# A graph network on one core: dense node tiles moved from the gather stages into two attention layers, with one PSUM bank each for sums, rows and transposes

## What was changed

Node steps are left out of every third source step and every fourth destination step. In layers 0 and 1 they run through step 11 and then at two of every seven steps up to the last gather step. Aggregation sums stay in bank 5, rows in bank 6, transposes in bank 7, and the softmax moves to bank 2, a node bank, with waits that keep node and softmax uses of it apart. VectorE's softmax parts that read PSUM move ahead of the logits in their step. The `y_bank` parameter, of which only the value 1 was in use, goes away.

```diff
 def src_nodes(i):
-    return 1
+    return 0 if 0 <= i < NT and i % 3 == 2 else 1
 def dst_nodes(i):
-    return 1
+    return 0 if 0 <= i < NT and i % 4 == 3 else 1
 def layer_nodes(l):
     if l < LAYERS - 1:
-        return list(range(FIRST, 10))
+        return [i for i in range(FIRST, NT) if i < 12 or i % 7 in (3, 6)]
...
         def node_pe(pe, i, u, on, between=None, z_free=None):
...
+                    if z_free is not None:
+                        pe.wait_ge(soft_dve, z_free)
                     nc.tensor.matmul(bank[2][:, :].rearrange("p (j f) -> p j f", j=J), parts[:, :],
                                      bias_rows(LAST_AT, D, J), start=True, stop=False)
...
-        def agg_bank(t):
-            return bank[5] if t % 2 == 0 else bank[1]
-        def row_bank(t):
-            return bank[(6, 0, 2)[t % 3]]
+        def soft_reads(l, i):
+            read = [(GROUP_FIRST[g + 1] - 1 + phase, soft_count(l, g, step, 6))
+                    for g in range(NG) for phase, step in ((3, 1), (5, 3), (8, 5), (9, 6))]
+            done = [n for at, n in read if at <= i]
+            return max(done) if done else None
...
+                    if any(group_of(i, phase) is not None for phase in (3, 5, 8, 9)):
+                        held = max([k for k in nodes_at if k < i], default=None)
+                        if held is not None:
+                            pe.wait_ge(act_x1T, count(0, min(nodes_at[held] - 3, DENSE_TILES - 1)))
...
-                        nc.tensor.transpose(bank[7][0:n, 0:P], logit_c[:, c:c + n], ident[:, :]).then_inc(soft_pe, 1)
+                        nc.tensor.transpose(bank[2][0:n, 0:P], logit_c[:, c:c + n], ident[:, :]).then_inc(soft_pe, 1)
...
                     if fused and on(LAG + 1):
                         t = i - LAG - 1
                         pe.wait_ge(b_v[1], count(b0 * 4, t, 4))
-                        nc.tensor.matmul(row_bank(t)[:, :], wv_s[:, l, :], g1T[:, t % 2, :], start=False, stop=True).then_inc(b_e[1], 1)
+                        nc.tensor.matmul(bank[6][:, :], wv_s[:, l, :], g1T[:, t % 2, :], start=False, stop=True).then_inc(b_e[1], 1)
                     if fused and on(LAG):
                         t = i - LAG
...
-                        if t >= 2:
-                            pe.wait_ge(b_v[1], count(b0 * 4, t - 2, 4))
...
+                        if b0 + t:
+                            pe.wait_ge(b_v[1], count(b0 * 4, t - 1, 4))
                         for j in range(J):
-                            mm = nc.tensor.matmul(agg_bank(t)[:, j * P:(j + 1) * P], hr[:, t % 3, j, :], sel[:, t % 2, j, :],
+                            mm = nc.tensor.matmul(bank[5][:, j * P:(j + 1) * P], hr[:, t % 3, j, :], sel[:, t % 2, j, :],
                                                   start=True, stop=True)
...
                     if fused and on(LAG + 2):
                         t = i - LAG - 2
                         pe.wait_ge(relu_ready, count(b0, t))
+                        if b0 + t:
+                            pe.wait_ge(b_rows, b0 + t)
                         for j in range(J):
-                            mm = nc.tensor.transpose(row_bank(t)[:, j * P:(j + 1) * P], hT[:, t * T + j * P:t * T + (j + 1) * P],
+                            mm = nc.tensor.transpose(bank[7][:, j * P:(j + 1) * P], hT[:, t * T + j * P:t * T + (j + 1) * P],
                                                      ident[:, :])
...
                     if fused and on(LAG):
                         t = i - LAG
-                        if t >= 3:
-                            pe.wait_ge(b_rows, count(b0, t - 3))
...
-                        nc.tensor.matmul(row_bank(t)[:, :], ws_s[:, l, :], hT[:, t * T:(t + 1) * T], start=True, stop=False)
-                    if l and i == FIRST:
-                        pe.wait_ge(b_rows, b0 - 1)
-                    node_pe(pe, *node)
+                        if b0 + t:
+                            pe.wait_ge(relu_ready, b0 + t)
+                        nc.tensor.matmul(bank[6][:, :], ws_s[:, l, :], hT[:, t * T:(t + 1) * T], start=True, stop=False)
+                    node_pe(pe, *node, z_free=soft_reads(l, i))
```

More of the change, by code:

```diff
@@ L349, in node_store, with node_pe @@
                 sp.dma_start(rows_of(out, node_row(t)), ob[:, k]).then_inc(o_out[k], 16)
-        def node_pe(pe, i, u, on, y_bank=1):
+        def node_pe(pe, i, u, on, between=None, z_free=None):
             if on(0):
@@ L367, in h3 @@
                     if on(7) and not on(4):
-                        pe.wait_ge(dve_node, step_at(i - 1, Z_STEP if y_bank == 1 else 2))
+                        pe.wait_ge(dve_node, step_at(i - 1, Z_STEP))
+                    if z_free is not None:
+                        pe.wait_ge(soft_dve, z_free)
                     nc.tensor.matmul(bank[2][:, :].rearrange("p (j f) -> p j f", j=J), parts[:, :],
@@ L379, in y @@
                     pe.wait_ge(act_xT, count(0, t))
-                    if on(6) and y_bank == 1:
+                    if on(6):
                         pe.wait_ge(act_h2T, count(0, i - 6))
@@ L384, in y @@
                     for j in range(J):
-                        mm = nc.tensor.matmul(bank[y_bank][:, j * P:(j + 1) * P], xT[:, k, j * P:(j + 1) * P], w2a_s[:, :],
+                        mm = nc.tensor.matmul(bank[1][:, j * P:(j + 1) * P], xT[:, k, j * P:(j + 1) * P], w2a_s[:, :],
                                               start=True, stop=True)
                     mm.then_inc(pe_y, 1)
-            for part in (h3, y) if y_bank == 1 else (y, h3):
-                part()
+            h3()
+            y()
+            if between is not None:
+                between()
             if on(4):
@@ L401, in node_pe @@
                 if on(6):
-                    pe.wait_ge(dve_node, step_at(i, Z_STEP if y_bank == 1 else 2))
+                    pe.wait_ge(dve_node, step_at(i, Z_STEP))
                 elif on(4):
@@ L411, in node_pe @@
                 pe.wait_ge(dve_node, step_at(min(i, DENSE_TILES) if isinstance(i, int) else i, Y_STEP))
-                if on(6) and (y_bank != 1 or not on(1)):
+                if on(6) and not on(1):
                     pe.wait_ge(act_h2T, count(0, t - 1))
@@ L496, in had_sums, with node_zy @@
             return on(2) or on(7)
-        def node_zy(dve, i, u, on, y_bank=1):
+        def node_zy(dve, i, u, on):
             if not (has_sums(on) or had_sums(on)):
@@ L516, in y @@
                     dve.wait_ge(pe_y, count(0, i - 1))
-                    nc.vector.scalar_tensor_tensor(yb[:, (u - 1) % 2], bank[y_bank][:, :].rearrange("p (j f) -> p j f", j=J), 0.0,
+                    nc.vector.scalar_tensor_tensor(yb[:, (u - 1) % 2], bank[1][:, :].rearrange("p (j f) -> p j f", j=J), 0.0,
                                                    xr[:, (u - 1) % 4], ALU.max, ALU.add).then_inc(dve_node, 1)
@@ L520, in y @@
                     passed(dve, dve_node, n)
-            for n, part in enumerate((z, y) if y_bank == 1 else (y, z)):
-                part(at + n)
+            z(at)
+            y(at + 1)
         def node_inv(dve, i, u, on):
@@ L685, in out_steps @@
             assert n >= DENSE_TILES + 10
-        def agg_bank(t):
-            return bank[5] if t % 2 == 0 else bank[1]
-        def row_bank(t):
-            return bank[(6, 0, 2)[t % 3]]
-        def nodes_done(l):
-            return LAYER_NODES[l] + len(layer_nodes(l)) - 1
+        def soft_reads(l, i):
[3 more added lines that the diff above has]
+            return max(done) if done else None
         def soft_count(l, g, step, steps):
@@ L1167, in _, with layer_step @@
                 b0 = l * NT
-                def layer_step(i, on, node, l=l, b0=b0):
+                nodes_at = {i: LAYER_NODES[l] + n for n, i in enumerate(layer_nodes(l))}
+                def layer_step(i, on, node, l=l, b0=b0, nodes_at=nodes_at):
                     fused = l < LAYERS - 1
@@ L1190, in layer_step @@
                         for k, (lane, e) in enumerate(((lane_m, 0), (lane_m, P - 1), (lane_z, 0), (lane_z, P - 1))):
-                            mm = nc.tensor.matmul(bank[7][0:1, P + k * GC:P + k * GC + n], lane[:, e:e + 1], ident[:, 0:n],
+                            mm = nc.tensor.matmul(bank[2][0:1, P + k * GC:P + k * GC + n], lane[:, e:e + 1], ident[:, 0:n],
                                                   start=True, stop=True)
@@ L1198, in layer_step @@
                         for k in range(2):
-                            nc.tensor.matmul(bank[7][0:n, 3 * P + k:3 * P + k + 1], row_fac[0:1, k, 0:n], one[0:1, 0:1],
+                            nc.tensor.matmul(bank[2][0:n, 3 * P + k:3 * P + k + 1], row_fac[0:1, k, 0:n], one[0:1, 0:1],
                                              start=True, stop=True)
-                        nc.tensor.matmul(bank[7][:, 3 * P + 2:3 * P + 3], one[0:1, :], row_w[0:1, 0:1],
+                        nc.tensor.matmul(bank[2][:, 3 * P + 2:3 * P + 3], one[0:1, :], row_w[0:1, 0:1],
```

(61 more changed lines are left out.)

## What the kernel has to compute

```python
# x: (100000, 128); src, dst: (25000,); edge_attr_3: (25000, 3)
m = jax.nn.relu(concat([x[src], edge_attr_3]) @ W1.T + b1)
x = layernorm(x + jax.nn.relu(concat([x, segment_sum(m, dst)]) @ W2.T))
h = x
for l in range(3):
    q, k, v = h @ Wq[l] + bq[l], h @ Wk[l] + bk[l], h @ Wv[l] + bv[l]
    logits = sum(q[dst] * k[src], -1) / sqrt(128)
    e = exp(logits - segment_max(logits, dst)[dst])
    alpha = e / max(segment_sum(e, dst)[dst], 1e-16)
    h_new = segment_sum(alpha[:, None] * v[src], dst) + h @ Ws[l] + bs[l]
    h = relu(h_new) if l < 2 else h_new
out = layernorm(x + h)
```

## Where the time went without the edit

| what | value |
|---|---|
| time, median of 3 (lowest to highest) | 2507.64 us (2503.69 to 2508.34) |
| profiled execution, its own time | 2504.75 us |
| span of the profile | 2502.9 us |
| TensorE matmuls busy | 2122.0 us (85%) |
| VectorE busy | 1985.1 us (79%) |
| ScalarE busy | 1691.9 us (68%) |
| GpSimd busy | 1330.4 us (53%) |
| mean DMA rate | 169 GB/s |

### Its profile

How to read it: one execution, slowest core, us unless ns; L and a number is a source line. 1 busy time by engine, 2 the same in 40 slices (tenths; PEclk the granted TensorE clock), 3 DMA queues, 4 the chain that set the end, 5 groups by cost and what they waited for, 6 DMA issues and landing times. The chain is left out here.

```text
span 2502.9 us, 52169 instructions
## 1 busy us (share of the span) xinstructions
PE 2122.0 (85%) x14280; PEld 1689.7 (68%) x14280; DVE 1985.1 (79%) x9884; ACT 1691.9 (68%) x3948; POOL 1330.4 (53%) x1381
## 2 busy tenths in 40 slices
PE   5688888888999999998989989889998788589871
PEld 4566777667778888886667666766656666477771
DVE  6656666666699999998978887877878798699982
ACT  2467677776788999997745567545576565378872
POOL 2444444444316666661477732677615666236776
PEclk9889999999999999999979999899999899799996
DMA  7565566655556666653458875588855455455661
GB/s 108 107 154 162 161 173 174 169 163 161 174 159 175 188 187 184 188 175 106 132 166 243 238 210 153 167 224 238 232 166 159 145 166 153 107 168 180 189 199 52
DMA packets 563583, 422.63 MB, mean 169 GB/s; under 512 B 82484, under 2 KB 490464, under 8 KB 563295
## 3 DMA queue, kind: packets, MB, share of 16 engines
q1 hardware_dynamic: 518959, 330.25, 45.8%
q0 software_dynamic: 43904, 88.44, 13.8%
q10 hardware_dynamic: 432, 0.60, 0.2%
HBM read 225.91 MB, written 194.74 MB: 168 GB/s over the span
## 5 line engine op out<-in xcount | busy, mean ns | idle before, releaser
L980 POOL DMA_INDIRECT er<-u,slot_rows x588 | 565.6, 962 | 444.0 <-issue 314.5
L974 POOL DMA_INDIRECT found_rows<-table_d,chunk_i x196 | 194.5, 992 | 385.2 <-DVE chunk_i L1540 340.7
L456 ACT ACTIVATE ob<-zb,fbias,ri 128x128 f32<-128x128 f32 x784 | 320.7, 482 | 2.5 <-DMA out_rows<-ob 2.5
L1027 POOL DMA_INDIRECT out_rows<-hT,logit_c x196 | 196.3, 1001 | 146.1 <-issue 143.0
L980 POOL DMA_INDIRECT er<-in_x,dst_all x196 | 186.3, 950 | 119.9 <-issue 99.9
L727 DVE SCALAR_TENSOR_TENSOR g1T<-bseg,g1T,bank 128x128 f32<-128x128 uint8 x567 | 196.2, 346 | 47.2 <-PE bank L1233 21.7
L548 DVE TENSOR_SCALAR x<-yb,mv,ri 128x128 f32<-128x128 f32 x784 | 230.1, 360 | 0.0
L372 PEld LDWEIGHTS bank<-ws_s,h2T 128*128 128x128 f32 x1568 | 217.3, 201 | 9.4
L980 POOL DMA_INDIRECT er<-in_x,src_all x196 | 185.2, 945 | 68.0 <-issue 59.4
L372 PE MATMUL bank<-ws_s,h2T 128*128 128x128 f32 x1568 | 216.8, 283 | 0.0
L385 PE MATMUL bank<-w2a_s,xT 128*128 128x128 f32 x1568 | 214.8, 282 | 0.7 <-DVE ri L529 0.7
(11 more groups left out here) (251 smaller groups left out, 5571.5 us busy)
## 6 DMA issues: line engine op xcount, KB each, us to landing
xr<-in_x SPq DMA_DIRECT2D x196, 256.0 KB
u<-e SPq DMA_DIRECT2D x196, 256.0 KB
out_rows<-ob SPq DMA_DIRECT2D x196, 256.0 KB
hs_d<-er SPq DMA_DIRECT2D x147, 256.0 KB, 2.8
u<-r SPq DMA_DIRECT2D x98, 256.0 KB, 3.1
hr<-hs_d SPq DMA_DIRECT2D x98, 256.0 KB
bseg<-seg_d SPq DMA_DIRECT2D x147, 128.0 KB
msg_d<-mrow SPq DMA_DIRECT2D x49, 256.0 KB, 2.6
```

What stands on the lines that cost most here:

```text
L456: op = nc.scalar.activation(ob[:, k, j, :], zb[:, u % 4, j, :], ACT.Identity, scale=ri[:, u % 4, 0, j:j + 1], bias=fbias[:, u % 4, j:j + 1])
L974: gp.indirect_dma_start(found_rows[:, k, j, :], None, table_d, bass.IndirectOffsetOnAxis(chunk_i[:, c], 0)).then_inc(rank_in[k], 16)
L980: gp.indirect_dma_start(er[:, t % 4, j, 0:D], None, rows, bass.IndirectOffsetOnAxis(ids[:, t * J + j:t * J + j + 1], 0)).then_inc(done[t % ...
L1027: gp.indirect_dma_start(out, bass.IndirectOffsetOnAxis(scat_all[:, t * J + j:t * J + j + 1], 0), hT[:, t * T + j * P:t * T + (j + 1) * P], ...
```

## Expected

It took a TensorE-VectorE-GpSimd gather loop to bound the source stage, GpSimd's gathers the destination, and nearly full TensorE layers 0 and 1. Sum: 2507.6 - 66 + 98 = 2540 us; predicted 2538 us, range 2495 to 2570.

## Timing with the edit

Slower: a run takes 3.9% more time than it did.

The kernel after took 2603.72 us (median of 8 runs, 2599.07 to 2609.58), the kernel before 2505.66 us on the same chip (2499.85 to 2508.34): a ratio of 1.0394 with a 95% interval of 1.0379 to 1.041, so 98 us or 3.9% slower. The forecast was 2538 us with a range of 2495 to 2570.

A forecast was written before the change was run, and what follows sets the result against it.

The forecast's parts named there:

- The direction: Whole kernel: the change makes it slower, given a chance of 0.77.
- The source stage, forecast 33 us shorter: Source stage with 16 node tiles fewer: 0.7 us off each of 49 steps, 33 us in all.
- The plain step: Source stage: of three steps, one runs at TensorE's own pace, without a wait for gathered rows, 9.8 us.
- The full loop: Source stage: the other two of three steps take one loop through TensorE, VectorE, GpSimd's gathers and landing, 23.6 us.
- the forecast 11.1: Source stage: mean step in us after the change, 33.4 us over three steps, down from 11.8.
- The destination stage, forecast 33 us shorter: Destination stage with 12 node tiles fewer: 8.3 us a tile falls until GpSimd stops it at 7.5, 33 us off.
- GpSimd's pace of 1.24 us a gather: Destination stage: 36 gathers in 50 us fill 45 at this pace, so GpSimd limits a tile to 7.5 us.
- Layers 0 and 1, forecast 90 us longer: Layers 0 and 1 with 13 more node tiles each: 40 us for ten beside gathers, 5 for three, 45 a layer.
- single banks cost little: Aggregation with single banks: little cost, as it already follows a matmul waiting for the same carry; no size given.
- the rival, that they serialise the aggregation: Follow-up's rival, layers 0 and 1: single banks serialise aggregation, 25 us or more each; no chance given.
- The output stage, forecast 8 us longer for 2 more node tiles: Output stage: two more node tiles add 8 us.
- The way to the other side: Whole kernel about 2475 us: source gives 76, destination 41, layers hide all but 80; faster by over 0.2% had chance 0.16.

## Afterwards

### Why the prediction was wrong

**Main cause.** The change moved node tiles from a stage that returned nothing for them into stages that charge for them. The source stage lost 16 node tiles and took 641.7 us in place of 637.1; layers 0 and 1 got 26 more and took 772.4 us in place of 673.1, of which 88.7 us are the node tiles' and 10.6 the new banks', waits' and order's. With only the 16 source node steps put back (and 14 taken out of layers 0 and 1, 2 out of the output stage) the kernel took 2534.29 us in place of 2603.72 (34 us over the old kernel in place of 98). The source stage returned nothing since it is bound by a loop: TensorE's step, VectorE's chunk index at its end, GpSimd's two gathers by that index (the rank gathers) and then its four gathers of feature rows, and TensorE again two steps on. With the rank gathers issued one tile later, so that the loop spans three steps, the new kernel took 2442.8 us and the old one 2461.65 us: then the same change gains 19 us, and its source stage is 110 us shorter.

**The direction** was right: slower, by what the layers charge over what the gather stages give back. The size was not: 98 us in place of 32, above the range.

**The source stage, forecast 33 us shorter, was 4.6 us longer.** That a step without a node tile shortens only the loop that starts in it was right: TensorE idled 6.3 us after it, for rows that hung on the step before. The step that failed was the pace of the others, "one plain TensorE step of 9.8 and one full loop of 23.6", 33.4 us in three steps. The trace shows 11.7 (377.35 to 389.08 us) and 25.6 (389.08 to 414.67), 37.3 together.

The plain step was too short for two reasons. First, the 11.79 us step that it was read from holds a wait for rows of 1.62 us, which leaves 10.2; 9.8 is what the 2.01 us in front of that step would leave. In the new kernel with the loop lengthened, a step with a node tile behind one without takes 10.0 us. Second, after the idle 6.3 us the granted clock was 0.50, the lower level of 1.2 GHz, for 3.8 us, and the steps that begin behind such a wait took 11.7 and 11.9 us (377.35 and 414.67), 1.7 to 1.9 more than 10.0. That is the pattern which the Trainium skill describes in "TensorE: Matmul & The Clock Gate", section "HAM oscillation — how this bites in real kernels": bursts of matmuls with waits for DMA between them, each burst starting at the lower clock. This trace agrees, with 1.86 us for the eight matmuls that take 1.05 at full clock.

The full loop was too short since its first step begins right behind another with a node tile. TensorE then waits 0.94 us for VectorE's `zb`, and its way to the last matmul that VectorE needs takes 8.6 us in place of the 7.3 of the forecast. The rest of the loop is close to the forecast: 6.8 us to the chunk index, 0.8 to GpSimd, 7.3 for six gathers, 2.1 for landing, 25.6 together. In the old kernel with the loop lengthened, where no wait for rows is left, the steps, each behind another with a node tile, settled at 11.28 us.

The forecast also counted its gain from a step of 11.8 us, where the mean step of the old source stage was 12.26. Against the mean of 12.36 in the new one the forecast 11.1 is off by 1.26 us; 0.46 of that cancels, since the start was too short by as much, and the other 0.80 us in 48 steps are the 38 us missed.

**The destination stage, forecast 33 us shorter, gave 22.7 us.** I let it fall to GpSimd's pace of 1.24 us a gather, 7.5 us a tile. By the forecast's own figures, 8.3 less 7.5 us for 49 tiles, that would be 39 us, so the 33 doesn't follow from them. GpSimd issued 37 gathers in the 50 us from 850 on, 46 us of work by that pace, so it was near but not at its limit. What failed is that the other steps kept their length: in groups of four, the step without a node tile took 4.0 us, the next 10.4 or 12.1, the other two 8.5 each, 31.5 to 33.2 us in place of the old 34.2. In the next step TensorE waited 2.13 us for VectorE's `eri`. Where the next step took 12.1 us, the granted clock behind that wait was 0.64 (873 to 877 us), against 1.00 in the one of 10.4. A term that was mis-sized by 10 us.

**Layers 0 and 1, forecast 90 us longer, took 99.3 us more.** Here the mechanism was right: TensorE was nearly full beside the aggregation (46 to 48 of 50 us), and a tile there now takes 6.2 us in place of 5.0. With the node steps of before and only the new banks, waits and order, these layers took 10.6 us more; the 26 node tiles thus cost 88.7 us. That single banks cost little is right for them: the rival, that they serialise the aggregation, asked for 50 us or more.

**Layer 2, forecast unchanged, took 19.4 us more.** The forecast didn't look at it, since its node tiles stay. But the softmax moved into a bank of the node tiles there too, and in layer 2 these run in most of the softmax steps. With the node steps all where they had been, layer 2 took 17.8 us more already. So the new banks, waits and order together cost layer 2 its 19 us. How they share it stays open. A bank of its own for layer 2's softmax gave 4.5 us back in one profile, not much more than the 2.6 us by which kernels with the same layer 2 differ, and the whole time hardly changed (2598.9 us). The other 15 us are left with VectorE's new order only by elimination, and the granted clock in layer 2 was also lower in that kernel, 0.89 against 0.95. The old order in the shared bank was worse by another 19.1 us: TensorE waited 22.3 us in place of 10.1 at the node tiles for VectorE's softmax reads, over some 250 us. So the shared bank needs the new order.

**The output stage, forecast 8 us longer for 2 more node tiles,** took 1.0 us more.

**The sum.** The terms missed by +38 (source), +10 (destination), +9 (layers 0 and 1), +19 (layer 2) and -7 us (output): 69 us together, beside the 66 us between forecast and measurement (2603.72 - 2538). The terms come from single profiles, the 66 us from medians.

**The way to the other side** that the forecast named, in which each missing source tile pays its full 4.75 us, didn't come in this kernel; with the loop lengthened each pays 6.9 us, more than that.

### What to carry to other kernels

Before work is taken out of a stage, look for a loop that runs over several engines and steps, and ask which step's work it holds: work taken from one step shortens only the loops that pass through it, and the idle time this makes on TensorE can come back as a lower clock. Lengthening such a loop by one step (issuing the dependent gather one tile later) was worth 36 us to the old kernel and about 155 us to the new one (from 98 us over the old kernel to 55 us under it, each compared on one chip), and it turned the same change from a loss into a gain. The pace of a stage without its present wait can't be had by taking the wait off the step: the next wait, here VectorE's part of the node tile, is already there. And where a scratch bank is moved beside other work, look at every stage that shares the code, also those whose work stays.

### What the runs showed of the hardware that I had not expected

- An idle stretch of 6.3 us on TensorE was followed by 3.8 us at a granted clock of 0.50. With such stretches in every third step of the source stage the mean granted clock there was 0.91 (150 to 450 us), against 0.97 in the old kernel, and it was 1.00 once the loop was lengthened and the stretches were gone.
- In the source stage GpSimd issued gathers of 128 rows back to back mostly every 1.24 to 1.25 us (0.94 us and 0.30 us in front), in the old kernel and in the new one, also where the DMA share of the stretch was 0.19 and where it was 0.90. Some took longer: in the destination stage single ones took 1.17 and 1.34 us in place of 0.94.
